# Attention's value projection in two groups of 512 columns, with ScalarE's copy of the first bank moved ahead of the second unit's exponentials

**Profiler page.** The page is one execution under the profiler, slowest core; times in us unless marked ns, Lnnn a source line. Parts: engine busy times, 40 slices in busy tenths (PEclk is TensorE's granted clock), DMA queues, the critical chain, the costliest instruction groups (busy, mean ns, idle before and its releaser), DMA issues. The chain is left out here.

```text
span 1504.7 us, 28825 instructions
## 1 busy us (share of the span) xinstructions
PE 1352.4 (90%) x9933; PEld 1100.4 (73%) x9957; DVE 843.4 (56%) x2168; ACT 711.4 (47%) x1540; POOL 549.0 (36%) x525
## 2 busy tenths in 40 slices
PE   0789898999999999999999978499999989999998
PEld 0788667888888888888888856367677655555675
DVE  7999635555555555555555444355555454555454
ACT  4466535555555555455555434356556424444100
POOL 3888511111111101111111118467776412222675
PEclk9999998999999999999999979799999999999999
DMA  8000299200000000000000108510111133332464
GB/s 233 2 1 1 84 386 385 97 0 0 0 0 0 0 0 0 0 0 0 0 0 0 40 1 189 114 46 29 42 44 45 40 128 106 104 105 93 136 215 146
DMA packets 71692, 105.75 MB, mean 70 GB/s; under 512 B 7824, under 2 KB 56144, under 8 KB 71360
## 3 DMA queue, kind: packets, MB, share of 16 engines
q1 hardware_dynamic: 57872, 69.80, 13.9%
q0 software_dynamic: 13744, 34.94, 8.3%
HBM read 48.79 MB, written 64.59 MB: 75 GB/s over the span
## 5 line engine op out<-in xcount | busy, mean ns | idle before, releaser
L565 POOL TENSOR_TENSOR ln_out<-ln_centred,ln_inv 128x1024 f32<-128x1024 f32 x16 | 38.0, 2374 | 355.9 <-PE bank L841 333.6
L1029 ACT COPY prob_t<-turned 128x512 f32<-128x512 f32 x128 | 75.2, 587 | 186.5 <-PE turned L750 186.5
L822 PE MATMUL bank<-qkv_input_hi,qk_weights_hi 128*128 128x256 f32 x512 | 156.1, 305 | 0.0
L458 PE MATMUL s4d_acc<-mix,prod_re 128*128 128x128 f32 (+1 forms) x512 | 100.8, 279 | 55.9 <-DVE mix L422 44.9
L822 PE MATMUL bank<-qkv_input_lo,qk_weights_hi 128*128 128x256 f32 x512 | 145.0, 283 | 0.0
L822 PE MATMUL bank<-qkv_input_hi,qk_weights_lo 128*128 128x256 f32 x512 | 144.9, 283 | 0.0
L458 PEld LDWEIGHTS s4d_acc<-mix,prod_re 128*128 128x128 f32 x512 | 78.8, 194 | 57.8 <-issue 44.8
L1022 ACT ACTIVATE prob<-scores,neg_max 128x257 f32<-128x257 f32 x256 | 119.5, 478 | 2.5 <-DVE neg_max L1140 2.5
L495 POOL TENSOR_TENSOR ln_pair<-ln_square 128x512 f32<-128x512 f32 (+1 forms) x33 | 42.5, 1287 | 211.0 <-ACT ln_square L517 210.8
L822 PEld LDWEIGHTS bank<-qkv_input_hi,qk_weights_hi 128*128 128x128 f32 x512 | 97.8, 191 | 3.7 <-issue 3.7
L1140 DVE TENSOR_REDUCE neg_max<-scores 128x2 f32<-128x514 f32 x128 | 82.9, 687 | 30.6 <-PE scores L740 29.6
(11 more groups left out here) (314 smaller groups left out, 3729.6 us busy)
## 6 DMA issues: line engine op xcount, KB each, us to landing
expert_rows_by_region<-zeros SPq DMA_DIRECT2D x34, 1024.0 KB, 10.7
expert_rows<-expert_rows_by_region SPq DMA_DIRECT2D x72, 128.0 KB, 2.0
expert_out_by_tile<-expert_out POOLq DMA_DIRECT2D x72, 128.0 KB, 2.0
out<-store SPq DMA_DIRECT2D x32, 256.0 KB, 2.6
coef<-in_x SPq DMA_DIRECT2D x4, 1024.0 KB, 15.7
gate<-in_gate POOLq DMA_DIRECT2D x4, 704.0 KB, 10.7
up<-in_up POOLq DMA_DIRECT2D x4, 704.0 KB, 22.7
kept_normed<-normed_ring SPq DMA_DIRECT2D x5, 512.0 KB, 2.6
```

Source lines behind the costliest of these rows:

```text
L458: nc.tensor.matmul(out, prod_re[:, half, k].rearrange("p a b -> p (a b)"), moving, start=True, stop=False)
L822: ins = nc.tensor.matmul(proj[:, query, :], ws[:, which, k, cols], xs[:, k, :], start=(k == 0 and n == 0), stop=(k == KC - 1 and n == 2))
L1029: nc.scalar.copy(prob_t[:, u % 2], turned[:]).then_inc(turn_stored, 1)
```

**Old kernel.**

| what | value |
|---|---|
| median of three runs | 1510.52 us (1507.34 to 1512.65) |
| profiled execution, own time | 1506.87 us |
| profiled execution, span | 1504.7 us |
| granted TensorE clock, mean | 0.976 |
| TensorE matmul busy | 1352.4 us (90%), 9933 instructions |
| TensorE weight load busy | 1100.4 us (73%) |
| VectorE busy | 843.4 us (56%) |
| ScalarE busy | 711.4 us (47%) |
| GpSimd busy | 549.0 us (36%) |

**Computes.**

```python
h = _L0_tok_ref(x, ...)                                  # [16, 256, 512]
h = concatenate([cls_tok, h], axis=1)                    # [16, 257, 512]

def _L0_attn_ref(x, Wq, bq, Wk, bk, Wv, bv, Wo, bo):     # on layernorm(h), 8 heads of 64
    q, k, v = x @ Wq + bq, x @ Wk + bk, x @ Wv + bv
    weights = softmax(einsum('bdsh,bdth->bdst', q, k) / sqrt(8))
    feats = einsum('bdst,bdth->bdsh', weights, v)
    return feats @ Wo + bo

h = h + _L0_attn_ref(layernorm(h), ...)
h = h + _L0_ffn_ref(layernorm(h), ...)                   # shared expert, and top 2 of 8 routed experts
```

**Modification.**

`values` does two groups in place of four. Each group is 128 tokens by all 512 features, fills one whole bank, and uses matmuls of 512 columns, so that there are 24 matmuls for each sequence in place of 48. The first group goes to the first bank and the second to the second, and neither waits for a copy of this sequence's values. ScalarE copies 512 columns at a time, twice in place of four times, and the first copy stands between the exponentials of unit 0 and unit 1. The counts in the waits follow (10 steps of `proj_done` and 2 of `v_done` for each sequence, in place of 12 and 4).

```diff
+    PROJ = 2 * PAIRS + QT
...
                 def turn_cls_query(b):
                     pe.wait_ge(cs_norm, b + 1)
-                    pe.wait_ge(v_done, 4 * b + 3)
+                    pe.wait_ge(v_done, QT * b + 1)
...
                 def values(b):
                     pe.wait_ge(vo_lo_done, 1)
                     for qt in range(QT):
-                        for half in range(2):
-                            if qt == 1:
-                                pe.wait_ge(v_done, 4 * b + half + 1)
-                            elif half == 1:
-                                pe.wait_ge(cs_exp, b + 1)
-                            elif not isinstance(b, int) or b:
-                                pe.wait_ge(ct_stored, b)
-                            else:
-                                pe.wait_ge(qk_done, 8)
-                            cols = slice(half * CHANNELS, (half + 1) * CHANNELS)
-                            for k in range(KC):
-                                for n, (xs, ws) in enumerate(((x_hi, v_hi), (x_lo, v_hi), (x_hi, v_lo))):
-                                    ins = nc.tensor.matmul(proj[:, half, :], xs[:, k, qt * P:(qt + 1) * P],
-                                                           ws[:, k, cols], start=(k == 0 and n == 0),
-                                                           stop=(k == KC - 1 and n == 2))
-                            ins.then_inc(proj_done, 1)
+                        if qt == 1:
+                            pe.wait_ge(cs_exp, b + 1)
+                        elif not isinstance(b, int) or b:
+                            pe.wait_ge(ct_stored, b)
+                        else:
+                            pe.wait_ge(qk_done, 8)
+                        for k in range(KC):
+                            for n, (xs, ws) in enumerate(((x_hi, v_hi), (x_lo, v_hi), (x_hi, v_lo))):
+                                ins = nc.tensor.matmul(bank[:, qt, :], xs[:, k, qt * P:(qt + 1) * P], ws[:, k, :],
+                                                       start=(k == 0 and n == 0), stop=(k == KC - 1 and n == 2))
+                        ins.then_inc(proj_done, 1)
...
                 def output(b, oc, following):
...
                         if following:
-                            pe.wait_ge(v_done, 4 * (b + 1) + 4)
+                            pe.wait_ge(v_done, QT * (b + 1) + QT)
...
                 def open_sequence(b):
...
                     exps(b, 0)
-                    exps(b, 1)
                     for qt in range(QT):
-                        for half in range(2):
-                            act.wait_ge(proj_done, 12 * b + 9 + 2 * qt + half)
-                            nc.scalar.copy(v[:, qt, half * CHANNELS:(half + 1) * CHANNELS],
-                                           proj[:, half, :]).then_inc(v_done, 1)
+                        act.wait_ge(proj_done, PROJ * b + 9 + qt)
+                        nc.scalar.copy(v[:, qt, :], bank[:, qt, :]).then_inc(v_done, 1)
+                        if qt == 0:
+                            exps(b, 1)
```

More of the change, by code:

```diff
@@ L712, in normalise_tokens @@
                     ln.pool_sum_squares(pool, b)
-                    pool.wait_ge(proj_done, 12 * b)
+                    pool.wait_ge(proj_done, PROJ * b)
                     ln.pool_scale(pool, b)
@@ L721, in _ @@
                     ln.pool_sum_squares(pool, SEQS + t)
-                    pool.wait_ge(proj_done, 12 * SEQS)
+                    pool.wait_ge(proj_done, PROJ * SEQS)
                     pool.wait_ge(ln.inv_done, SEQS + t + 1)
@@ L799, in weigh_cls_query @@
                     pe.wait_ge(cpt_stored, b + 1)
-                    pe.wait_ge(v_done, 4 * b + 4)
+                    pe.wait_ge(v_done, QT * b + QT)
                     for pair in range(PAIRS):
@@ L1033, in store_projected @@
                     pair, query = divmod(i, 2)
-                    act.wait_ge(proj_done, 12 * b + i + 1)
+                    act.wait_ge(proj_done, PROJ * b + i + 1)
                     if not query:
@@ L2188, in shared_loads @@
             sp.wait_ge(cleared, 16 * CLEARS)
-            sp.wait_ge(proj_done, 12 * SEQS)
+            sp.wait_ge(proj_done, (2 * PAIRS + QT) * SEQS)
             for name in ("gate_shared", "up_shared"):
```

**Outcome.** The edit saved 0.99% of the run time.

The changed kernel takes 1494.44 us (median; 1492.27 to 1498.40), against 1509.79 us for the kernel before. The ratio is 0.9901 (95% interval 0.9873 to 0.9928): about 15 us faster, between 11 and 19. The forecast was 1494 us, between 1488 and 1502.

The account below looks back on a forecast made before the run. TensorE was taken to bound attention; 1.28 us off each projection less 0.2 us for the longer copy, net about 1.05 us times 16 sequences, gave 17 us and 1494 us, between 1488 and 1502 us.

Parts of the forecast that it names:

- TensorE bounds attention, so what is taken off it comes off the end: Attention, 265 to 520 us: TensorE's matmuls busy 250.47 of 255 us, so a microsecond less there shortens the whole.
- Both stops go, for 0.86 us with their restarts: Value projection: waits for class exponentials and first values copy vanish; 6.78 us would be 5.92 us for 48 matmuls.
- 24 wide matmuls at 0.213 us and 0.01 us each make 5.5 us: Value projection: halved matmul count and one start take about 5.5 us, making the projection 1.28 us shorter.
- The last copy gives back 0.2 us: Ahead of the output projection: last values copy grows from 384 to about 588 ns, lengthening the 0.24 us wait.
- Unit 1's exponentials come later and nobody on the path needs them: ScalarE in attention: they come about 1 us later, but are needed only after the output projection, 8 us on.
- The net gain of a sequence counted 16 times: Whole of attention: about 1.05 us net for each sequence, times 16, gives 17 us.
- The strongest way to a slower kernel, a matmul of 512 columns at 0.29 us: Value projection: 24 take 7.0 us, no gain, longer copy stays, about 1517 us; given little, slower at 0.03.

**Why the prediction was right, and where a step of it missed.**

**The main cause** is that TensorE no longer stops inside the value projection. Before, it stopped twice for each sequence but the first: for the class query's exponentials, and for ScalarE's first values copy, which came behind unit 1's exponentials. The whole change made attention 13.2 us shorter, taken from the class query's transposes behind the first value projection to those behind the last. With the first two of ScalarE's copies moved ahead of unit 1's exponentials in the kernel before, and nothing else changed, the second stop vanished and attention got 10.1 us shorter. With a bank for each group but the 48 narrow matmuls kept, both stops vanished and attention got 11.5 us shorter, the longer last copy already taken off.

**TensorE bounds attention, so what is taken off it comes off the end: right.** One sequence's projection went from 6.78 to 5.70 us. With the longer wait behind it, that is 0.87 us net, and in the middle of attention a sequence takes 40.67 us in place of 41.52, 0.85 us less. The opposite test agrees: with one copy of 512 columns more behind the projection TensorE waited 0.49 us longer, a sequence took 0.48 us longer, and attention 7.3 us.

**Both stops go, for 0.86 us with their restarts: right in mechanism, low by about 0.1 us.** These are the starts on either side of the two stops before the change:

```profile
558.17 0.28 PE L841 MATMUL bank<-v_weights_lo,qkv_input_hi 128*128 128x256 f32 x1
558.48 0.39 PE L841 MATMUL bank<-v_weights_hi,qkv_input_hi 128*128 128x256 f32 x1
558.70 0.28 PE L841 MATMUL bank<-v_weights_hi,qkv_input_lo 128*128 128x256 f32 x1
...
559.89 0.28 PE L841 MATMUL bank<-v_weights_lo,qkv_input_hi 128*128 128x256 f32 x1
560.57 0.39 PE L841 MATMUL bank<-v_weights_hi,qkv_input_hi 128*128 128x256 f32 x1 [0.41 <-ACT values L1052]
560.79 0.28 PE L841 MATMUL bank<-v_weights_hi,qkv_input_lo 128*128 128x256 f32 x1
```

Two spacings of 0.12 us became 0.53 us at the first stop and 0.90 us at the second, a loss of 0.29 and 0.66 us. The runs agree. The stop for the first copy is worth 0.67 us (6.78 to 6.11 us for the projection when ScalarE's order alone was changed). With the separate banks but narrow matmuls the projection took 5.81 us, another 0.30 us, which is the stop for the class exponentials. Together 0.97 us. The prediction doubled the 2.96 us of the last 24 matmuls, which began with a slow start (0.22 us to the next in place of 0.12), and so counted that start twice: 5.92 us where 48 unbroken ones took 5.81.

**24 wide matmuls at 0.213 us and 0.01 us each make 5.5 us: this step missed.** They took 5.70 us. Behind the first, 23 wide matmuls start 5.35 us apart in all, 232.6 ns each, and 47 narrow ones 5.58 us, 118.7 ns each, both at a granted clock of 1.00. Read as a fixed part and a part for each column, that is an estimate of 5 ns a matmul and 0.445 ns a column, not the 0.417 ns that 2.4 GHz gives with 0.01 us on top. So the forecast's 0.42 us for fewer and wider matmuls (5.92 to 5.5) was 0.11 us (5.81 to 5.70): with the 48 matmuls of 256 columns put back into the changed kernel, attention was only 1.7 us longer. The projection's gain was 1.08 us, not 1.28.

The Trainium skill, "TensorE: Matmul & The Clock Gate", section "Back-to-back issue gap", gives 518 cycles for 512 columns and 262 for 256 at the warm clock, 216 and 109 ns. This case's traces show 233 and 119 ns for the kernel's split operands (float32r in the kernel), and the measurement decides. The same section has a sustained figure of about 131 ns for 512 columns, which these matmuls do not come near.

**The last copy gives back 0.2 us: right.** ScalarE's copies of the values went from 384 to 589 ns, and the wait ahead of the output projection from 0.25 to 0.46 us. The Trainium skill, "ScalarE: Activation LUTs", section "What ACT_TABLE_LOAD costs", puts an element of an ACTIVATE instruction at 0.833 ns for each lane; an estimate by it for 256 more columns is 0.213 us, and the trace agrees with 0.205. The same section lets back-to-back ACTIVATEs overlap by about 93 ns; two neighbouring copies, in the kernel with one copy more, showed 0.11 us.

**Unit 1's exponentials come later and nobody on the path needs them: right, with one exception.** Behind the first sequence, of the waits of TensorE's matmuls that come in every sequence, only the one ahead of the output projection grew; a single wait of 0.3 us for GpSimd's layernorm input is new. In the first sequence VectorE normalises unit 1 ahead of the class softmax, so the transposes waited for it: that projection took 6.14 us, against 5.88 us before, when it had no stops at all.

**The net gain of a sequence counted 16 times: it should have been 15.** The first sequence had no stops to lose. The terms as measured give 15 x 1.08 for the projections, less 15 x 0.21 for the waits and 0.26 for the first sequence, 12.8 us, where the forecast had 17. The timed gain is 15 us with an interval from 11 to 19, which holds both, so the nearness of 1494 to 1494.44 us is partly luck: stops priced too low on one side, and wide matmuls too cheap, one sequence too many and nothing for the first on the other, left the forecast gain some 4 us above what the terms measured. In 21 later runs the kernel before had a median of 1507.38 us, which is 13 us above 1494.44. The traces put 13.2 us in attention; what the timed 15 us have beyond that lies within the scatter of the times.

**The strongest way to a slower kernel, a matmul of 512 columns at 0.29 us: did not come about.** It cost 0.233 us.

**What to carry to other kernels.**

Where the engine that bounds a stage fills, waits for a copy, and fills again, give each round its own bank, or move the copy ahead of work that is not urgent. Here either alone removed the wait for the copy: with the copies moved ahead and the banks shared as before, the projection went from 6.78 to 6.11 us, and with a bank for each group, a sequence took 40.67 us with the copy moved ahead and 40.66 without. Price a stop from the last start ahead of it to the second start behind it, which has the restart in it, and not by the idle time alone: the stop for the first copy showed 0.41 us idle and was worth 0.67 us. The copy that ends such a section was on the path here, so merging small copies into a large one lengthened the exposed part, by 0.21 us for 256 more columns.

**What the runs showed of the hardware.**

- A matmul of float32r operands, each behind a weight load of its own, took 0.119 us for 256 columns and 0.233 us for 512 at a granted clock of 1.00, by estimate 0.445 ns a column and about 5 ns of its own. Halving the count of matmuls that are already 256 columns wide saved 2% (5.81 to 5.70 us).
- After a stop, the first matmul of 256 columns is followed by the next only after 0.22 us in place of 0.12: a restart costs about 0.1 us beside the idle time, even where the wait is as short as 0.2 us. A stop is not needed for it: the projection's first matmul, right behind other products, showed the same (0.22 to 0.23 us with 256 columns, 0.35 in place of 0.23 with 512).
- Two ScalarE copies in a row of 512 columns each, 0.59 us long, started 0.48 us apart.
- What follows the last value projection's transposes took 650.6, 649.3, 650.8, 651.2, 647.8 and 654.1 us in the traces of the six kernels, though they differ there by no more than one wait of up to 0.7 us. The steps from one sequence's transposes to the next in the middle of attention agreed within 0.05 us in each trace. For a change of 1%, the distance between two such marks in the stage concerned tells more than the total.
